# Merge, GLU, first experts and latent projections moved into the second attention's program, as one pipeline per block of tokens

## The edit

The programs from the merge to the split become the front of the causal attention's program (`MiddleFront`). GLU goes through the blocks in the order 0, 2, 3, 1. While TensorE runs the first experts (block 0), blocks 2 and 3 (batch 1) are normed, projected and split; the attention begins with batch 1, and blocks 1 and 0 are normed and projected between the products of its first maximum pass. Norm statistics come from 512-column products in place of 128-column ones. The experts' outputs are weighted ahead of the down product and summed in one bank; their weights are spread by 8 small bf16 products inside the loop. The latent weights are folded into matrices of 128 rows. The parts lie in the attention's ring buffers 1 and 2 until they are sent, and only then are these cleared and loaded. In both attentions GpSimd now clears the rings (before, VectorE did most of it) and the values are kept unpadded. The final sum with x reads the PSUM banks directly. Semaphores are cleared inside later programs.

```diff
     def scope(self):
 
         outer = self.sem_ctx, self.sems
-        with ExitStack() as ctx:
-            self.sem_ctx, self.sems = ctx, []
-            yield
-            sems = self.sems
-            with self.nc.Block() as block:
-                @block.gpsimd
-                def _(pool):
-                    for s in sems:
-                        pool.sem_clear(s)
+        ctx = ExitStack()
+        self.sem_ctx, self.sems = ctx, []
+        yield
+        self.stale.append((ctx, self.sems))
         self.sem_ctx, self.sems = outer
+
+    def clear_stale(self, pool):
+
+        for _, sems in self.stale:
+            for s in sems:
...
+        vst_cleared = k.sem(f"{tag}_vst_cleared")
         vstaged = k.sem(f"{tag}_vstaged")
+        first_of = [min(i for i, u in enumerate(units) if u[1] == b) for b in range(2)]
...
                 def load_part(i, p):
 
-                    g, b = i // 2, i % 2
-                    if front and i < 2:
+                    g, b = units[i]
+                    if i == first_of[b]:
                         sp.wait_ge(front.sent[b][p], 32)
                     if i < RING and p == 0:
...
-                if front:
-                    front.sync_first(sp, load_part)
-                    mirror(0)
-                    rows(0, 0)
+                front.sync_first(sp, load_part)
+                mirror(0)
+                rows(0, 0)
+                if first_of[1 - units[0][1]] == 1:
                     front.sync_second(sp)
                     load(1)
                 else:
-                    load(0)
-                    mirror(0)
                     load(1)
-                    rows(0, 0)
+                    front.sync_second(sp)
                 for i in range(UNITS):
...
+                def clear(i):
+                    nc.gpsimd.memset(ka[i][64:MROW, :, :], 0.0).then_inc(k_cleared[i], 1)
+                    pool.wait_ge(k_cleared[i], 1)
+                    nc.gpsimd.memset(ka[i][MROW:KROWS, :, :], 1.0).then_inc(k_cleared[i], 1)
+                    pool.wait_ge(k_cleared[i], 2)
+                    nc.gpsimd.memset(qa[i][64:KROWS, :, :], 0.0).then_inc(q_cleared[i], 1)
+                    pool.wait_ge(q_cleared[i], 1)
+
+                clear(0)
+                front.gpsimd_first(pool)
...
+                for i in range(2):
+                    nc.gpsimd.memset(vst[i][:, :, :, :], 0.0).then_inc(vst_cleared, 1)
+                    pool.wait_ge(vst_cleared, 2 * i + 1)
+                    nc.gpsimd.memset(vst[i][:, :, :, HD:HD + 1], 1.0).then_inc(vst_cleared, 1)
+                    pool.wait_ge(vst_cleared, 2 * i + 2)
+                front.before_ring(pool, 1)
+                clear(1)
+                front.gpsimd_second(pool)
+                front.before_ring(pool, 2)
...
+                front.tensor_first(pe)
                 pe.wait_ge(const_ready, CONSTS)
                 for n in range(own_from):
                     max_unit(0, n)
-                    if front:
-                        front.tensor_second(pe, n)
+                    front.tensor_second(pe, n)
                     if n == first_half + 1:
...
+                front.scalar_first(act)
+                front.scalar_second(act)
                 stage(0)
                 rows(0, 0)
+                front.scalar_third(act)
...
-                for b in range(RING):
-                    nc.vector.memset(qa[b][64:KROWS, :, :], 0.0).then_inc(q_cleared[b], 1)
-                    nc.vector.memset(ka[b][MROW:KROWS, :, :], 1.0).then_inc(k_cleared[b], 1)
-                if front:
-                    front.vector_first(dve)
...
+                for n in range(NBLK if residual else 0):
+                    dve.wait_ge(final_turned, n + 1)
+                    nc.vector.tensor_tensor(k.x[:, sl(n)], k.x[:, sl(n)], k.bank[n % 2][:, :], ALU.add)\
+                        .then_inc(final_copied, 1)
...
+    GLU_ORDER = [0, 2, 3, 1]
+    CHUNKS = FF0 // 128
...
+    def send(self, sp, h, p):
+        sp.wait_ge(self.part_ready[h][p], 4)
+        for which, lin in enumerate((self.d["q_lin"], self.d["k_lin"])):
+            sp.dma_start(lin[p][:, sl(h, SEQ)], self.halves[h][which][p]).then_inc(self.sent[h][p], 16)
+
+    def sync_first(self, sp, load_part):
+        d = self.d
+        sp.dma_start(self.idx_i[:, :, :], d["moe_idx"]).then_inc(self.small_in, 16)
+        sp.dma_start(self.wgt[:, :, :], d["moe_wgt"]).then_inc(self.small_in, 16)
+        sp.dma_start(self.w1[:, :, :], d["moe_w1"]).then_inc(self.moe_in, 16)
+        sp.dma_start(self.w2[:, :, :, :], d["moe_w2"]).then_inc(self.moe_in, 16)
+        for p in range(3):
+            self.send(sp, 1, p)
+        for p in range(3):
+            load_part(0, p)
+
+    def sync_second(self, sp):
+        for p in range(3):
+            self.send(sp, 0, p)
+
+    def gpsimd_first(self, pool):
+        k, nc = self.k, self.k.nc
+        self.k.clear_stale(pool)
...
+    def gpsimd_second(self, pool):
+        nc = self.k.nc
+        steps = [(b, which) for b in (1, 0) for which in range(2)]
+        for n, (b, which) in enumerate(steps):
+            pool.wait_ge(self.evac_ready, n + 1)
+            pool.wait_ge(self.part_ready[0][0], n + 1)
+            nc.gpsimd.tensor_tensor(self.evac[n], self.evac[n], self.part(which, 0, b), ALU.subtract)\
+                .then_inc(self.rest_pool, 1)
+            if n:
+                self.low(pool, n - 1, *steps[n - 1])
+        self.low(pool, 3, *steps[3])
...
+    def before_ring(self, pool, slot):
+
+        for p in range(3):
+            pool.wait_ge(self.sent[2 - slot][p], 32)
...
+    def centre(self, pe, n, b):
+        nc, k = self.k.nc, self.k
+        nc.tensor.matmul(k.bank[n][:, :], k.m("center"), k.x[:, sl(b)], start=True, stop=True).then_inc(self.c_made, 1)
...
+    def project(self, pe, b, nq, nk, nv):
+
+        nc, k = self.k.nc, self.k
+        x = k.hn[:, sl(b)]
+        nc.tensor.matmul(k.bank[nq][:, :], self.fold[:, 0:128], x, start=True, stop=True).then_inc(self.proj_made, 1)
+        nc.tensor.matmul(k.bank[nk][:, :], self.wkv[:, 0:128], x, start=True, stop=True).then_inc(self.proj_made, 1)
+        for j in range(4):
+            last = nc.tensor.matmul(k.bank[nv][:, sl(j, TILE)], k.hn[:, sl(4 * b + j, TILE)], self.wkv[:, 128:256],
+                                    start=True, stop=True)
+        last.then_inc(self.proj_made, 1)
+
...
+        merge(0)
+        merge(1)
+        stat(0)
+        merge(2)
+        stat(1)
+        merge(3)
+        stat(2)
+        stat(3)
...
+            if n >= 2:
+                pe.wait_ge(self.glu_ready, n - 1)
+            xf = self.attn_t[:, sl(b)]
+            nc.tensor.matmul(bank[n % 2][:, :], k.m("W1", lo=c * 128, n=128), xf, start=True, stop=True)
+            nc.tensor.matmul(bank[2 + n % 2][:, :], k.m("W1", lo=FF0 + c * 128, n=128), xf, start=True, stop=True)\
+                .then_inc(self.up_made, 1)
+
...
+            if n == 13:
+                pe.wait_ge(self.added, 3)
+                pe.wait_ge(self.c_copied, 1)
+                self.centre(pe, 6, 3)
+            if n == 14:
+                pe.wait_ge(self.csq_ready, 3)
+                pe.wait_ge(self.c_copied, 2)
+                self.group_stats(7, (0, 1, 2))
...
+        for n in range(4 * NC):
+            up(n)
+            if n >= 1:
+                lower(n - 1)
+            beside(n)
+        lower(4 * NC - 1)
+
+        pe.wait_ge(self.group_ready, 1)
+        pe.wait_ge(self.c_copied, 3)
+        self.group_spread(pe, 0, 6)
+        self.group_spread(pe, 1, 7)
+        pe.wait_ge(self.added, 3)
+        self.group_spread(pe, 2, 4)
+
...
+            if e >= 2:
+                pe.wait_ge(self.weighted, 4 * (e - 1))
+            elif e == 1:
+                pe.wait_ge(self.added, 4)
+            else:
+                pe.wait_ge(self.hn_ready, 2)
+            nc.tensor.matmul(bank[4 + e % 2][:, :], self.pick[:, e:e + 1].to_broadcast([3 * EXPERTS, 128]),
+                             self.rows[:, :], start=True, stop=True).then_inc(self.wbc_made, 1)
+
...
+            nc.tensor.matmul(bank[3][:, :], self.w2[:, e, c, :], self.hid[n % 4], start=n == 0,
+                             stop=n == EXPERTS * NC - 1).then_inc(self.moe_down, 1)
...
+        for n in range(N):
+            moe_up(n)
+            if n == 1:
+                weights(0)
+            if n % NC == 2 and n + 2 < N:
+                weights(n // NC + 1)
+            if n >= 2:
+                moe_lower(n - 2)
+            if n == 2:
+                pe.wait_ge(self.hn_ready, 1)
+                self.project(pe, 2, 2, 6, 7)
+            if n == 7:
+                pe.wait_ge(self.hn_ready, 2)
+                pe.wait_ge(self.rest_ready, 2)
+                pe.wait_ge(self.v_copied, 1)
+                self.project(pe, 3, 2, 6, 7)
+            if n == 12:
+                pe.wait_ge(self.rest_ready, 4)
+                pe.wait_ge(self.v_copied, 2)
+                pe.wait_ge(self.added, 4)
```

(194 more changed lines are left out.)

661 lines of the change are left out of this document (391 added, 270 removed).

## What the kernel has to compute

```python
x1 = x + HYBRID_RATIO * attn_out + (1.0 - HYBRID_RATIO) * ssm_out
xf = rms(x1, norm_ffn_w)
u = xf @ W1
a, g = jnp.split(u, 2, axis=-1)
ff = jax.nn.silu(a) * g @ W2
return x1 + ff
...
# first experts, on layernorm(x); topk 2 of 8, ff 512
h = jax.nn.gelu(jax.lax.ragged_dot(xs, w1, tokens_per_expert), approximate=False)
ys = jax.lax.ragged_dot(h, w2, tokens_per_expert)
ys = ys * flat_w[order][:, None]
out = jnp.zeros_like(xf).at[tok].add(ys)
return out.reshape(sl, bs, hs) + bias
...
# latent attention, on layernorm(x); 16 heads of 8, causal
c_kv = x @ W_dkv.T
q = (x @ W_dq.T @ W_uq.T).reshape(B, T, nh, hs).transpose(0, 2, 1, 3)
q_lat = jnp.einsum('bhtd,hdl->bhtl', q, k_eff)
attn = jnp.einsum('bhtl,bsl->bhts', q_lat, c_kv) / math.sqrt(hs)
attn = jnp.where(causal_mask[None, None], -jnp.inf, attn)
attn = jax.nn.softmax(attn, axis=-1)
ctx = jnp.einsum('bhts,bsl->bhtl', attn, c_kv)
```

## Baseline

| | before |
|---|---|
| median of 3 runs | 2280.06 us (2272.35 to 2289.49) |
| the profiled execution | 2283.65 us, its span 2281.9 us |
| granted TensorE clock, mean over the span | 0.856 |
| PE busy | 1823.7 us (80%) |
| DVE busy | 1552.8 us (68%) |
| ACT busy | 1398.3 us (61%) |
| POOL busy | 676.2 us (30%) |
| HBM | read 160.56 MB, written 7.21 MB |

### Profiler output for the unedited kernel

One profiled execution on the slowest core, in us unless ns is written; L12 is line 12 of the kernel. 1 busy time (PEld: TensorE's weight loads), 2 busy tenths in 40 slices (PEclk: granted clock), 3 DMA queues, 4 the chain that ended last, 5 costly groups with the idle time before them and its releaser, 6 DMA issues. The chain is left out here.

```text
span 2281.9 us, 32065 instructions
## 1 busy us (share of the span) xinstructions
PE 1823.7 (80%) x10443; PEld 761.7 (33%) x10446; DVE 1552.8 (68%) x1549; ACT 1398.3 (61%) x2920; POOL 676.2 (30%) x369
## 2 busy tenths in 40 slices
PE   6799999976886666766666887379998985999985
PEld 1333333333333333333332343124333333333331
DVE  6788888816999999999995322456555634465463
ACT  2377777757999999999993132225454553443432
POOL 1000000003999999999994001100000000000000
PEclk8799999987978887788787988569898896899996
DMA  4211121004666665666661010242232000000000
GB/s 146 54 25 25 25 40 20 2 10 139 208 203 207 200 200 196 196 200 201 199 202 42 27 47 1 72 74 50 39 48 42 16 1 15 0 0 0 0 5 14
DMA packets 56962, 182.30 MB, mean 80 GB/s; under 512 B 8373, under 2 KB 11728, under 8 KB 55312
## 3 DMA queue, kind: packets, MB, share of 16 engines
q1 hardware_dynamic: 56200, 179.74, 26.9%
q10 hardware_dynamic: 648, 1.04, 0.2%
HBM read 160.56 MB, written 7.21 MB: 74 GB/s over the span
## 5 line engine op out<-in xcount | busy, mean ns | idle before, releaser
L680 DVE TENSOR_REDUCE attn_mx<-banks 128x1 f32<-128x1024 f32 (+7 forms) x512 | 502.4, 990 | 180.7 <-PE banks L485 121.7
L630 ACT ACTIVATE attn_probs<-banks 128x512 f32<-128x512 f32 (+3 forms) x896 | 446.0, 550 | 282.2 <-PE banks L513 181.8
L1753 POOL TENSOR_TENSOR hc<-st,ct 128x1024 f32<-128x1024 f32 x256 | 598.7, 2366 | 46.3 <-DVE st L1711 46.2
L1711 DVE TENSOR_TENSOR_SCAN st<-da,banks 128x1024 f32<-128x1024 f32 x256 | 566.6, 2269 | 19.6 <-DVE banks L1703 13.2
L1676 ACT ACTIVATE ut<-b_turned,x_now 128x128 f32<-128x128 f32 x1280 | 389.8, 388 | 2.9 <-PE banks L1569 1.2
L513 PE MATMUL banks<-attn_qa,attn_ka 99*128 99x512 bf16 (+3 forms) x896 | 274.1, 375 | 21.1 <-DMA attn_qa<-attn_mrow 19.0
L1668 ACT ACTIVATE da<-dt,a_now 128x1024 f32<-128x1024 f32 x256 | 284.2, 1138 | 10.6 <-DVE st L1711 8.9
L1569 PE MATMUL banks<-mats,ut 128*128 128x128 f32 x1280 | 237.8, 328 | 58.4 <-DVE st L1711 38.4
L533 PE MATMUL banks<-attn_probs,attn_vst 128*32 128x256 f32 (+3 forms) x3584 | 273.4, 376 | 4.1 <-ACT attn_osb L621 3.8
L483 PE MATMUL banks<-attn_ka,attn_qa 64*128 64x512 bf16 (+3 forms) x512 | 203.1, 397 | 77.1 <-DMA attn_ku<-attn_ka 55.6
L1592 PE MATMUL banks<-hc,onecol 128*32 128x512 f32 x1024 | 182.8, 795 | 97.8 <-POOL onecol L1744 89.0
(11 more groups left out here) (422 smaller groups left out, 1850.4 us busy)
## 6 DMA issues: line engine op xcount, KB each, us to landing
dt<-dt_rows SPq DMA_DIRECT2D x256, 512.0 KB, 4.5
attn_qa<-q_lin SPq DMA_DIRECT2D x144, 64.0 KB
attn_qu<-attn_qa SPq DMA_DIRECT2D x16, 512.0 KB, 4.2
moe_w<-in_moe_w SPq DMA_DIRECT2D x2, 2048.0 KB, 10.1
attn_ka<-k_lin SPq DMA_DIRECT2D x63, 64.0 KB
mats<-in_mats SPq DMA_DIRECT2D x1, 2844.5 KB, 15.0
attn_ku<-attn_ka SPq DMA_DIRECT2D x8, 256.0 KB, 5.0
q_lin<-qparts SPq DMA_DIRECT2D x6, 256.0 KB
```

The lines of the kernel that those rows point to most:

```text
L630: nc.scalar.activation(probs[s % 4][:, jj, c0:BLK], scores_exp[jj][:, c0:BLK], ACT.Exp, scale=scale).then_inc(probs_ready, 1)
L680: nc.vector.reduce_max(mx[:, qt, j:j + 1], scores_max[n % 2][:, 0:w], AX.X)\
L1711: nc.vector.tensor_tensor_scan(st[n % 4][:, :], da[n % 4][:, :], pair[:, :, :].rearrange("p h t -> p (h t)"), 0.0, ALU.mult, ALU.add).then ...
L1753: nc.gpsimd.tensor_tensor(hc[n % 8][:, :], st[n % 4][:, :], ct[:, b * SEQ:(b + 1) * SEQ], ALU.mult)\
```

## On the chip

Change in run time: -4.0%.

| | before | after |
|---|---|---|
| median | 2282.45 us (2272.35 to 2289.49, 4 runs) | 2193.12 us (2174.31 to 2198.88, 4 runs) |
| ratio to before | | 0.9598, 95% interval 0.9525 to 0.967 |
| span of the profiled execution | 2281.9 us | 2186.0 us |
| granted TensorE clock, mean | 0.856 | 0.87 |
| PE busy | 1823.7 us | 1787.0 us |

The kernel is 4.0% faster, 89.3 us by the medians. The spans of the two profiled executions differ by 95.9 us, and five moments on TensorE's timeline tell where they go. Here "half" is the first exponential product of 512 columns after the 128-column ones, which is where the first unit's second half starts. (A unit is 4 heads of one batch; its rows are worked off in two halves.)

What follows compares the result with a forecast made beforehand. TensorE bounds GLU and experts; elsewhere norms, barriers, copies and an HBM round trip do. 105 us saved, about 5 (clock) and 20 (first unit) given back, about 12 returned: net 92 less, 2188 us, range 2160 to 2228.

Steps and rivals of the forecast that it cites:

- The chain from merge to attention, 256.8 us, becomes 152 (105 less): Merge to the attention's first product: large products stay, norms, barriers, copies and HBM trip hide behind them; 152 us, 105 less.
- Merge and first norm 22 us: Start of the stretch from merge to attention: these stay a chain, 23.5 us before, 22 us kept.
- GLU 41 us and 9 us beside it: GLU: 16 steps of 2.57 us make 41 us, plus 9 us for centring, statistics and folded weights.
- Experts 55 us, 9 us beside, 9 us for ScalarE's copies, 7 us of norm handoffs: Experts: 64 products 55 us; batch 1's projections, centring, spread weights 9; copies ahead of a GELU about 9; norm handoffs 7.
- About 5 us lost to a lower clock as work gets denser: TensorE's clock: denser work lowers it, giving back about 5 us of the gain.
- About 20 us given back in the first unit: First attention unit: TensorE waits for batch 0's norms and projections, second-half rows queue on SyncE behind unit 2's loads; about 20 us.
- Fewer scope ends and the final sum return about 12 us: Scope ends and final sum: fewer scope ends and the changed sum save about 12 us.
- The strongest way to the other side: Expert steps stall 1.5 us each, clock falls a tenth, first unit waits 60 us: about 2310 us; slower by over 1% 0.03.

## Afterwards

### Why the prediction was right, and where its terms were off

**Main cause.** The kernel takes 2193.1 us where 2188 were forecast and 2282.5 measured before, because the stretch from the merge to the second attention fell from 256.7 to 145.6 us. Two things made it so. The larger one is that the stages became one program with fewer and wider products. With the latent projections and splits of both batches run after the experts' products and ahead of the attention, but in the new form, the stretch took 173.5 us, 83.2 us less than before. By the traces, the waits at the starts of programs fell there from 33.0 to 1.8 us and TensorE's busy time by 30.2 us. The wait of 49.2 us for split, HBM and loads fell to 26.6 us where only batch 1 was on the way, and to 8.3 us with batch 0's norms, projections and splits run in the meantime; so a part of the 83 us is overlap of the two batches. How the 83 us divide between wider products, fewer programs and this overlap was only read from the traces. The smaller cause is the hiding behind the experts: with batch 1's projections and split moved from between the experts' products to after them, the stretch grew by 27.5 us and the time by 29 us.

**The chain from merge to attention, 256.8 us, becomes 152 (105 less).** Right in mechanism, with a size 6.4 us too long: it took 145.6 us. Of that mechanism the hiding behind the experts, which the prediction put first, is the smaller part.

- *Merge and first norm 22 us*: it took 27.5 us (1219.6 to 1247.1) until the GLU ran steadily. Its first products came early, but TensorE then stood 11.7 us: VectorE's order had the norms of all four blocks and the token weights ahead of the first gated product. TensorE's wait began with half of the third norm, the fourth and the token weights still to do, and beside GpSimd's additions two of the instructions took 1.64 and 1.53 us instead of 0.69.
- *GLU 41 us and 9 us beside it*: 50.8 us (1247.1 to 1297.9).
- *Experts 55 us, 9 us beside, 9 us for ScalarE's copies, 7 us of norm handoffs*: 66.2 us in all (1297.9 to 1364.1), and 1.1 us more for the centring of block 0. The steps kept their 1.72 us through the copies, so the 9 us for ScalarE's copies were mis-sized and did not come; of the handoffs about 3 us came (waits of 1.55, 0.81 and 0.84 us).

**About 5 us lost to a lower clock as work gets denser.** Wrong in sign. The granted clock rose from 0.76 to 0.95 in this stretch and from 0.856 to 0.87 over the span; it had been low where TensorE idled. The Trainium skill says the same (TensorE: Matmul & The Clock Gate, Part 1: The HAM clock gate): "the default state is throttled, and activity releases the throttle." This trace agrees: the products right after the idle 11.7 us took 2.08 and 1.92 us, later ones 1.02.

**About 20 us given back in the first unit.** The term was mis-sized, 35.6 us, and half of its mechanism was wrong. TensorE waiting in order for batch 0's norms and projections is right: 16.8 us, gone when those steps ran ahead of the pass for the maxima. The other 18.8 us, ahead of the unit's second half, were put down to SyncE's order: its row maxima queue behind the loads of unit 2. But SyncE issued the maxima 0.4 us after they were ready. What held them was, first, VectorE, whose three short instructions took 10.3 us beside GpSimd's memsets; with the buffer cleared early they took 0.17 us each and the stretch fell by 11.2 us. Second, 18 loads in flight ahead of the maxima: with the maxima issued first the stretch fell by 6.5 us. Third, the mirrored copy of unit 1 (its queries and keys once more in SBUF, for the maximum products) came late (TensorE waited 3.93 us for it), and this part is of SyncE's order; it was taken away only together with the other two. With all three taken away the stretch was 15.0 us, against 35.3, and the kernel 2163.1 us.

**Fewer scope ends and the final sum return about 12 us.** Right in kind for the scope ends: the merge came 17.8 us earlier, and with the scope ends put back alone it came 13.4 us later again. From the first unit's second half to the end 2.5 us went; no run takes the final sum apart in them. Together that is 20.3 us.

That the sum came so near was partly luck, since the misses offset each other: -6.2 (chain, 111.2 against 105), -5 (clock), +15.6 (first unit) and -8.3 (scope ends) make -3.9 us, the difference between the 95.9 us of the spans and the 92 us forecast; by the medians 89.3 us went. **The strongest way to the other side** (about 2310 us) did not come: the experts' steps had no stalls of 1.5 us, the clock rose, and the first unit gave back 35.6 us, not 60.

### What to carry to other kernels

A chain of small programs is paid twice: in waits at each start (33 us here) and in the clock that idling takes away, so join the stages before trying to overlap them; here the new form (with batch 0's steps run during batch 1's trip through HBM) was worth 83 us of the stretch, and hiding batch 1 behind the experts 27.5 us. When a unit starts late, take all waits of the path away together: single fixes of 6.5 and 11.2 us left the span where it was (in one execution each), as the rest of the attention took 5.8 and 9.1 us more, while three fixes together were worth 30 us (median of four executions). Look at what GpSimd does beside the short VectorE instructions of a critical chain; a memset there can make 0.17 us into 3.5 us.

### What the runs showed of the hardware

- A VectorE instruction with one fp32 input in SBUF (128x16) ended 0.03 to 0.04 us after the GpSimd memset beside it: the three took 3.46, 3.53 and 3.32 us, and 0.17 us with the memsets elsewhere. A two-input TENSOR_TENSOR started within 0.01 us of a memset took 0.18 us. Products out of PSUM kept their time beside memsets (0.69 us in the expert loop), and so did reductions out of PSUM (0.42 us for 128x256). An instruction with two SBUF inputs of 128x512 took 0.69 us beside a memset and 1.64 us beside GpSimd's addition, which reads SBUF. The Trainium skill (SBUF — State Buffer, section "SBUF: two separate sides") has this as an exclusive lock on a pair of ports: whichever of the two engines starts first has it for the whole instruction, where VectorE's is in a two-port performance mode, or has two SBUF inputs and GpSimd's reads SBUF. The traces agree in when each instruction was held up; which mode the three ran in, no trace shows.
- GpSimd's memset of 4096 bf16 a partition took 3.50 us for 32 partitions and 3.51 us for 3 and for 35: between these the number of partitions did not matter.
- The three small transfers of the maxima (4 KB each), issued at the same time to 0.2 us, let TensorE start 6.3 us sooner with 18 loads of 64 KB behind them than in front of them.
